# Two recurrent layers with attention: 64-row tiles for layer 0's scores and 32-row chunks for layer 1's masks

**Profile.** One profiled execution on the slowest core, in us unless ns is written; L12 is line 12 of the kernel. 1 busy time (PEld: TensorE's weight loads), 2 busy tenths in 40 slices (PEclk: granted clock), 3 DMA queues, 4 the chain that ended last, 5 costly groups with the idle time before them and its releaser, 6 DMA issues.

```text
span 325.1 us, 5731 instructions; the slowest of 8 cores (319.0 to 325.1 us)
## 1 busy us (share of the span) xinstructions
PE 292.5 (90%) x1942; PEld 182.3 (56%) x1942; DVE 195.9 (60%) x721; ACT 174.4 (54%) x352; POOL 97.2 (30%) x143
## 2 busy tenths in 40 slices
PE   7559989999999989999999898999896989899995
PEld 5248656555767458764656464668463334335464
DVE  2547687737412887688476622768644886864054
ACT  1152377765757445633956278361657445548840
POOL 6100027484766600661855729100200000000000
PEclk9755699999999999999999799999879676976999
DMA  6927071304020222012245000000007000000001
GB/s 154 295 93 191 22 193 48 88 15 117 0 66 2 65 66 69 15 51 68 62 137 191 3 0 4 0 2 1 2 3 258 2 1 3 1 4 0 3 1 65
DMA packets 11884, 19.18 MB, mean 59 GB/s; under 512 B 1488, under 2 KB 4688, under 8 KB 11856
## 3 DMA queue, kind: packets, MB, share of 16 engines
q1 hardware_dynamic: 10848, 16.06, 16.8%
q10 hardware_dynamic: 1008, 2.76, 3.1%
HBM read 5.58 MB, written 0.52 MB: 19 GB/s over the span
## 4 chain that ended last, share of the span: by engine, by line
PE 58%; DVE 12%; ACT 10%; issue 6%; SPq 3%; DMA 3%; POOL 0%; DVEq 0%; ACTq 0%
PE bank L1216 10%; DVE bank L863 7%; PE bank L1162 5%; PE bank L1117 5%; ACT probs L656 5%; PE bank L1270 4%; PE bank L1163 4%; PE bank L1132 4%; PE bank L1320 2%; ACT probs L643 2%; PE bank L1178 2%; SPq L420 2%; PE bank L1200 2%; DVE rowmax L863 2%; PE bank L1232 2%
## 5 line engine op out<-in xcount | busy, mean ns | idle before, releaser
L863 DVE CUSTOM_DVE_ANT_0 bank<-bank,res 128x128 f32<-128x128 f32 (+3 forms) x256 | 117.9, 521 | 44.6 <-PE bank L1132 27.9
L643 ACT ACTIVATE probs<-bank 128x512 f32<-128x512 f32 (+1 forms) x96 | 45.7, 530 | 28.2 <-PE bank L1163 27.6
L656 ACT ACTIVATE probs<-bank 128x384 f32<-128x384 f32 (+1 forms) x96 | 42.4, 538 | 9.3 <-PE bank L1178 9.2
L1162 PE MATMUL bank<-q_two,k_lead 128*128 128x256 f32 (+2 forms) x128 | 43.3, 353 | 3.2 <-DMA q_max<-max_t 1.2
L490 POOL TENSOR_SCALAR_AFFINE_SELECT probs<-probs 128x256 f32<-128x256 f32 x64 | 24.2, 406 | 58.8 <-ACT probs L643 58.8
L1216 PE MATMUL bank<-probs,v 128*64 128x256 f32 (+3 forms) x256 | 41.5, 457 | 0.3 <-ACT probs L643 0.2
L1163 PE MATMUL bank<-q_max,k_rest 128*128 128x256 f32 (+2 forms) x128 | 39.2, 324 | 0.0
L551 ACT ACTIVATE o<-bank 128x512 f32<-128x512 f32 x24 | 14.5, 602 | 35.9 <-PE bank L1216 18.4
L504 POOL TENSOR_TENSOR key_sum<-key_sum,probs 128x512 f32<-128x512 f32 (+1 forms) x32 | 32.2, 1007 | 2.5
L1162 PEld LDWEIGHTS bank<-q_two,k_lead 128*128 128x128 f32 x128 | 24.0, 188 | 12.0 <-issue 5.8
L1117 PE MATMUL bank<-k_lead,q_max 64*128 64x256 f32 (+2 forms) x128 | 24.3, 413 | 7.1 <-DVE k_rest L816 3.5
(11 more groups left out here) (180 smaller groups left out, 431.9 us busy)
## 6 DMA issues: line engine op xcount, KB each, us to landing
q_two<-q_rest SPq DMA_DIRECT2D x32, 128.0 KB, 2.4
q_max<-q_max SPq DMA_DIRECT2D x16, 256.0 KB, 2.4
probs<-stg_dram ACTq DMA_DIRECT2D x2, 512.0 KB, 11.5
probs<-stg_dram SPq DMA_DIRECT2D x2, 512.0 KB, 4.9
q_st<-o SPq DMA_DIRECT2D x3, 256.0 KB, 2.7
k_st<-o SPq DMA_DIRECT2D x3, 256.0 KB, 3.1
q_two<-o SPq DMA_DIRECT2D x3, 256.0 KB, 3.2
q_max<-o SPq DMA_DIRECT2D x3, 256.0 KB, 3.6
```

The lines of the kernel that those rows point to most:

```text
L643: nc.scalar.activation(probs0[:, h % GH, a:b], ps[:, 0:b - a], ACT.Exp, scale=float(D0) ** -0.5).then_inc(drained(stp), 1)
L656: nc.scalar.activation(probs1[i][:, j, a:b], ps[:, 0:b - a], ACT.Exp, scale=float(D1) ** -0.5).then_inc(drained(name), 1)
L863: last = v.tensor_tensor_reduce(ps[:, at:at + w], ps[:, at:at + w], R("maskq")[:, T - w:T], 1.0, -3e38, ALU.add, ALU.max, (rowmax0, rowmax ...
L1162: mm(ps[:, o], k_lead[:, ks], queries(q_two[:, slot(h)], qs), start=True, stop=False)
```

**Timings so far.**

| | before |
|---|---|
| time, median of 3 runs | 325.04 us (324.45 to 326.23) |
| the profiled execution: its own time | 326.84 us |
| the profiled execution: span of the slowest core | 325.1 us (319.0 to 325.1 over the cores) |
| PE busy | 292.5 us (90%), 1942 matmuls |
| PE weight loads busy | 182.3 us (56%) |
| DVE / ACT / POOL busy | 195.9 / 174.4 / 97.2 us |
| chain of waits that ended last, by engine | PE 58%, DVE 12%, ACT 10%, issue 6%, DMA queue and DMA 6% |
| ScalarE copies `q_two<-q_max` | 32, 20.1 us busy |
| DMAs `q_two<-q_rest` / `q_max<-q_max` | 32 of 128 KB / 16 of 256 KB, 2.4 us to landing each |

**Reference program.**

```python
x = L0_attn_x                                   # (16, 512, 128), float32
xn = _layernorm(x)
s = _L0_attn_ref(xn, ...)    # 16 heads of 64; one key/value head of 64 for all, k = v; one null key; causal softmax
g = _silu(_L0_ffn_ref(xn, ...))                 # gated FFN, hidden 384
x = x + s * g
xn = _layernorm(x)
s = _L1_attn_ref(xn, ...)    # 16 heads of 8, causal softmax, projection
g = _silu(_L1_ffn_ref(xn, ...))                 # 64 small networks of 16 relu units
x = x + s * g
```

**Patch.**

- Layer 0's `st` step now stands for a pair of heads and one of three key parts, with two banks. Each span is four products for each head (keys lead x queries lead, keys rest x queries lead, keys lead x queries rest, and a row of -1 x the maxima), each over 64 rows, the two heads of the pair alternating between the lower and the upper half of the rows. `q_two`, `q_max` and the DMAs and copies that filled them are gone; `q_lead`, `q_rest` and `q_tops` hold four pairs each.
- Layer 1's masks are written in four chunks of 32 columns (twice 32 in the last part), each by a 32-row product for each of the four heads.
- `probs0` has room for six heads in place of four.
- The table ORDER is another one; the warming steps in it are now 128x128 float32 products of the identity, and there are more of them.

```diff
-RING = 8
+RING = 4
+PR = 6
...
-def slot(h):
-
-    return h % 2 * (RING // 2) + h % RING // 2
+def slot(p):
+
+    return p % RING
+
+
+def room(i, h):
+
+    return (i * H + h) % PR
...
+    ln.0@0 heat.3.1@0:3 heat.12.0@0:5 warm.6.67@0:2 nx.0@0 cut.0@0 xt.0@0:7 cut.4@0 prep0.0@0:1 kv@0:7 prep0.1@0:2
+    sm.0.0.0@0:70 sm.0.0.1@0:43 sm.0.1.0@0:61 qn@0:5 sm.0.1.1@0:57 cut.1@0 prep0.2@0:4 sm.0.0.2@0:31 sm.0.1.2@0:02
...
+    av1.1.1@0 ffo@0:2 st.1.2.0@0:1637 s1@1:2 st.1.2.1@0:0541 v1@1:6 ex.0@1:0 sm.1.0.0@1:7216 warm.8.69@0:4
+    sm.1.0.1@1:3710 ex.1@1:4 ex.2@1:3 st.1.2.2@0:4562 sm.1.0.2@1:1370 sm.1.1.0@1:6705 ex.3@1:4 mt.1.0@1:2
+    sm.1.1.1@1:1437 sm.1.1.2@1:6051 con.0@1:2 ex.4@1:7 ex.5@1:0 st.1.0.0@1:5132 ex.6@1:4 av1.2.0@0:0 st.1.0.1@1:6357
...
-                names = [stp + (j,) for j in range(GH)] if stp[1] == 1 else [stp]
+                names = [stp + (j,) for j in range(GH if stp[1] == 1 else 2)]
...
-        ident_b, maskk_b = sb("ident_b", [P, P], BF16), sb("maskk_b", [P, P], BF16)
+        ident_b, maskk_b = sb("ident_b", [P, 32], BF16), sb("maskk_b", [P, P // 32, P], BF16)
...
-        k_lead, k_rest = sb("k_lead", [P, T], F32R), sb("k_rest", [P, 2, T], F32R)
+        k_lead, k_rest = sb("k_lead", [P, T], F32R), sb("k_rest", [P, T], F32R)
         v0, s_null = sb("v0", [P, NB, D0]), sb("s_null", [P, H, NB])
-        q_rest = sb("q_rest", [P, 2, T], F32R)
-
-        q_two, q_max = sb("q_two", [P, RING, T], F32R), sb("q_max", [P, RING, T], F32R)
+        q_lead, q_rest = sb("q_lead", [P, RING, T], F32R), sb("q_rest", [P, RING, T], F32R)
+        q_tops, minus = sb("q_tops", [P, RING, T], F32R), sb("minus", [P, P], F32R)
 
         o0 = sb("o0", [P, H // 2, T])
-        probs0 = sb("probs0", [P, GH, 1280])
+        probs0 = sb("probs0", [P, PR, 1280])
...
-                    even, odd, made = slot(2 * p), slot(2 * p + 1), q_top[p % 4]
-                    rest = q_rest[:, p % 2, :].bitcast(F32)
-                    up, low = slice(0, D0), slice(D0, P)
-
-                    sp.wait_ge(drained(stp), after(i, stp))
-                    sp.sem_inc(passed, 1)
-                    sp.dma_start(q_two[low, even, :].bitcast(F32), rest[up]).then_inc(made, 16)
-                    sp.dma_start(q_two[up, odd, :].bitcast(F32), rest[low]).then_inc(made, 16)
-                    sp.dma_start(q_max[:, odd, :].bitcast(F32), q_max[:, even, :].bitcast(F32)).then_inc(q_odd[p % 4], 16)
-
                     if i == 0 and p < 3:
+                        sp.wait_ge(drained(stp), after(i, stp))
+                        sp.sem_inc(passed, 1)
                         late = slice(*STG[("qk", "sel", "exp")[p]])
...
-                            r, row = slot(GH * g + odd), (0 if odd else D0)
-                            sp.dma_start(q_max[row:row + 1, r:r + 2, :].bitcast(F32),
+                            r, row = slot(2 * g), D0 * odd
+                            sp.dma_start(q_tops[row:row + 1, r:r + 2, :].bitcast(F32),
                                          max_t0[8 * odd:8 * odd + 8, g % 2, :].bitcast(F32)).then_inc(q_rows[i][g], 16)
...
-                    even, odd = slot(2 * stp[1]), slot(2 * stp[1] + 1)
-                    copy(q_max[:, even, :], ps[:]).then_inc(lead_made[0], 1)
-
-                    act.wait_ge(lead_made[0], flow.lead[stp, i])
-                    copy(q_two[0:D0, even, :], q_max[0:D0, even, :].bitcast(F32))
-                    copy(q_two[D0:P, odd, :], q_max[D0:P, even, :].bitcast(F32)).then_inc(q_copied, 1)
+                    copy(q_lead[:, slot(stp[1]), :], ps[:]).then_inc(lead_made[0], 1)
...
-                    if u == 0 and (i >= 1 or h >= GH):
-                        act.wait_ge(probs_used, count(i, probs_used, h // GH))
+                    if u == 0 and 2 * (i * H // 2 + p) >= PR:
+                        act.wait_ge(probs_used, (i * H // 2 + p - PR // 2) // 2 + 1)
                     a, b = ((0, 512), (512, 896), (896, 1280))[u]
-                    act.wait_ge(filled(stp), nth(i, stp))
-                    ps = bank(stp)
-                    nc.scalar.activation(probs0[:, h % GH, a:b], ps[:, 0:b - a], ACT.Exp,
-                                         scale=float(D0) ** -0.5).then_inc(drained(stp), 1)
+                    for c in range(2):
+                        name = stp + (c,)
+                        act.wait_ge(filled(name), nth(i, name))
+                        ps = bank(name)
+                        nc.scalar.activation(probs0[:, room(i, 2 * p + c), a:b], ps[:, 0:b - a], ACT.Exp,
+                                             scale=float(D0) ** -0.5).then_inc(drained(name), 1)
                 elif kind == "st":
...
-            def masked(ps, u):
+            def masked(ps, u, c, rows):
 
                 if u < 2:
-                    mm(ps[:, 0:P], maskk_b[:], ident_b[:], start=True, stop=False, skip_group_check=True)
+                    mm(ps[:, 32 * c:32 * c + 32], maskk_b[rows, c], ident_b[rows, :], start=c == 0, stop=False, skip_group_check=True)
                 else:
-                    both_diag = ps[:].rearrange("p (n c) -> p n c", n=2)[:, :, 0:P]
-                    mm(both_diag, maskk_b[:], ident_b[:].unsqueeze(1).broadcast_to([P, 2, P]), start=True, stop=False,
+                    both_diag = ps[:].rearrange("p (n c) -> p n c", n=2)[:, :, 32 * c:32 * c + 32]
+                    mm(both_diag, maskk_b[rows, c], ident_b[rows].unsqueeze(1).broadcast_to([32, 2, 32]), start=c == 0, stop=False,
                        skip_group_check=True)
 
...
-                    pe.wait_ge(wq_cut, 2)
+                    pe.wait_ge(ident_loaded, 16)
                     pe.wait_ge(drained(stp), nth(i, stp))
                     for _ in range(stp[1]):
-                        mm(bank(stp)[:], wq_lead[:, 0], wq_lead[:, 0:NB], start=True, stop=True)
+                        mm(bank(stp)[:, 0:P], ident, ident, start=True, stop=True)
...
-                    h, u = stp[2:]
-                    if i == 0 and h == 0 and u == 0:
+                    p, u = stp[2:]
+                    if i == 0 and p == 0 and u == 0:
                         pe.wait_ge(setup_g, 7)
 
-                    if h % 2 == 0 and u == 0:
-                        p = h // 2
-                        pe.wait_ge(q_top[p % 4], count(i, q_top[p % 4], 2 * (p // 4 + 1)))
-                        pe.wait_ge(q_copied, count(i, q_copied, p + 1))
-                    if h % GH == 0 and u == 0:
-                        pe.wait_ge(q_rows[i][h // GH], 16 * 2)
-                    pe.wait_ge(drained(stp), nth(i, stp))
-                    ps = bank(stp)
+                    if u == 0:
+                        pe.wait_ge(drained("prep0", p), after(i, "prep0", p))
+                        if p % 2 == 0:
+                            pe.wait_ge(q_rows[i][p // 2], 16 * 2)
+                    s = slot(p)
                     for kb in ((0,), (1,), (2, 3))[u]:
                         ks, qs, o = SPANS[kb]
-                        mm(ps[:, o], k_lead[:, ks], queries(q_two[:, slot(h)], qs), start=True, stop=False)
-                        last = mm(ps[:, o], k_rest[:, h % 2, ks], queries(q_max[:, slot(h)], qs), start=False, stop=True)
-                    last.then_inc(filled(stp), 1)
+                        for n, (k, q) in enumerate(((k_lead[:, ks], q_lead), (k_rest[:, ks], q_lead), (k_lead[:, ks], q_rest), (minus[:], q_tops))):
+                            for c in range(2):
+                                name, rows = stp + (c,), slice(D0 * c, D0 * c + D0)
+                                if n == 0 and kb != 3:
+                                    pe.wait_ge(drained(name), nth(i, name))
+                                last = mm(bank(name)[:, o], k[rows], queries(q[rows, s], qs), start=n == 0, stop=n == 3)
+                                if n == 3 and kb != 2:
+                                    last.then_inc(filled(name), 1)
                 elif kind == "st":
                     g, u = stp[2:]
 
                     if u == 0:
                         pe.wait_ge(q1_rows[i][g], 16)
-                    for j in range(GH):
-                        name = stp + (j,)
-                        pe.wait_ge(drained(name), nth(i, name))
-                        masked(bank(name), u)
+                    for c in range(P // 32):
+                        for j in range(GH):
+                            name = stp + (j,)
+                            if c == 0:
+                                pe.wait_ge(drained(name), nth(i, name))
+                            masked(bank(name), u, c, slice(32 * j, 32 * j + 32))
                     for kb in ((0,), (1,), (2, 3))[u]:
                         ks, qs, o = SPANS[kb]
```

More of the change, by code:

```diff
@@ L113 @@
[L113 to L117, removed]
@@ new lines @@
+    sm.0.0.0@0:70 sm.0.0.1@0:43 sm.0.1.0@0:61 qn@0:5 sm.0.1.1@0:57 cut.1@0 prep0.2@0:4 sm.0.0.2@0:31 sm.0.1.2@0:02
+    vs@0:5 max.0.0@0 prep0.3@0:7 gate.0@0:6 sm.0.2.0@0:25 mt.0.0@0:3 null@0:0 sm.0.3.0@0:34 up.0@0:7 st.0.0.0@0:65
```

(69 more changed lines are left out.)

92 lines of the change are left out of this document (23 added, 69 removed).

**Predicted.** The prediction took TensorE to bound the kernel where the change acts. It summed 325.0 - 3.5 (idle time) - 3.5 (tile shape changes) + 2.5 (warming products) = 320.5 us, with a range of 311 to 331 us.

**After the run.** Change in run time: -4.4%.

| | before | after |
|---|---|---|
| time, median | 325.28 us (4 runs) | 311.14 us (4 runs) |
| ratio to before, 95% interval | | 0.9557 (0.9519 to 0.9595) |
| the profiled execution: its own time | 326.84 us | 311.22 us |
| span of the slowest core; median of the dies | 325.1; 321.7 and 322.0 us | 309.5; 308.6 and 308.3 us |
| mean granted clock, median of the dies | 0.910, 0.915 | 0.942, 0.937 |

The kernel before, timed again beside the experiments, took 325.3 to 325.9 us.

The account below looks back on a forecast made before the run.

Parts of the forecast that it names:

- The pair's 64-row products overlap, so the scores keep their time.: Layer 0 scores: four steps of two 64-row products, run at once, take 2.5 us per pair of heads, as before.
- The feared 0.05 us per pair: Layer 0 scores: poor overlap over 256 pairs costs 13 us, about 331 us total; slower by over 0.5% had chance 0.29.
- Some 25 changes of tile shape vanish, which gives 3.5 us.: Layer 0 on TensorE: score and maximum products now share a shape, so perhaps 25 shape changes vanish, saving 3.5 us.
- A third of some 10 us of idle time comes back, 3.5 us.: Layer 0, TensorE: of some 10 us idle in its 205 us, a third is given back, saving 3.5 us.
- The masks give nothing.: Layer 1: sixteen small mask products cost as much as four 256-column ones (0.61 us), less the change of shape.
- The warming products cost 2.5 us net.: Added warming products, sixteen in layer 1 and six at the start, cost some 2.5 us net of clock returned.

**Why the time fell by 14 us and not by 4.5.**

The kernel went from 325.28 to 311.14 us; 320.5 had been forecast, with the right direction and a third of the size.

**The main cause** is the new order of the work together with the room for six heads' probabilities that it uses. The changed kernel with the order of the kernel before (and room for six) took 334.37 us, 23.2 more. With the new order but room for four, and the ten score steps of 48 that then have to stand behind their denominator, the changed kernel took 323.57 us: 12.4 us of the gain are gone, at the same clock. Ahead of a denominator TensorE then stood for GpSimd's addition of the keys (1.67 us in one place, 0 with room for six; 3.5 us over three places), while the next group's scores weren't allowed yet; GpSimd rose from 3% to 9% of the chain of work that ended last, and TensorE's idle time from 24.6 to 32.0 us. Second comes the new start, which is part of the order: with the old start put back alone the kernel took 319.06 us, 7.9 more. None of these stands alone. The new code in the old order took 334.37 us, the old code in the new order with room for four 330.23 us, both slower than the kernel before. So the single effects, each taken from the changed kernel, don't add up to 14.1 us: 12.4 for the room, 7.9 for the start, 3.3 for layer 1's warming products, 2.4 for the masks. Whether an order made for room for four would get some of the 12.4 back was not tried; what is shown is that this order needs the room.

Step by step, as the prediction had it:

- *The pair's 64-row products overlap, so the scores keep their time.* Right: 0.23 us for two of 512 columns, and 46.5 us for all scores against 48.4. The feared 0.05 us per pair didn't come. (By the prediction's own terms it would have made 320.5 + 13 = 333.5 us and not 331.)
- *Some 25 changes of tile shape vanish, which gives 3.5 us.* Wrong in its reason: counted over TensorE's whole timeline, the changes into and out of the 64-row shape went from 82 to 88, because the scores now differ in shape from the products on 128 rows between which they stand. Score and maximum products of layer 0 do have 5.1 us less of their own (70.0 to 64.9), about 1 us of it clock, so the size came near by luck; in one and the same order with room for four they take 67.9 us in the old form and 68.1 in the new one. With the copies and transfers that fell away and the masks, the new code was worth 6.7 us in that order (330.23 to 323.57 us). (The line that 0.43 us was read from ends where a 128-row product starts, so it prices the way out of the shape, not in; the sum of both, 0.3 us, stays.)
- *A third of some 10 us of idle time comes back, 3.5 us.* This is the step that failed; it was the sum's only term for waiting. Total idle time did fall by only 2.3 us (26.9 to 24.6, with 7.0 us of warming products added), so idle time in the trace before was the wrong measure of what order and room can give. The sum had no term for the room at all, whose loss alone costs the changed kernel 12.4 us, and none for the start, worth 7.9 us in the same way. The trace before had shown the start: 3.5 us idle for the rest of the keys, 3.4 us of null product ahead of the first maxima, and a clock of 0.50 from 14 to 30 us (0.68 in the changed kernel).
- *The masks give nothing.* Wrong on TensorE: their own time fell from 14.0 to 6.1 us, since four row tiles work side by side: sixteen products of 32 columns hold the next one back by 0.11 us, sixteen of 64 columns by 0.12, where four 128-row ones of 256 columns took 0.54. In the kernel's time little of that arrives: with 128-row masks put back the kernel took 313.51 us, 2.4 more, and 4.7 us of idle time went.
- *The warming products cost 2.5 us net.* Wrong in sign for the sixteen in layer 1: without them the kernel took 314.42 us, 3.3 more. (The six at the start were not tried alone.) From 230 to 270 us its granted clock was 0.68, against 0.82 with them.

The strongest rival was the clock: its mean rose from 0.910 to 0.942 on the median core of one die, and on TensorE's own timeline the lower clock cost 29.6 us before and 17.9 after, the largest single difference between the two, bought with 7.0 us of warming products. It is a part (the warming products above) but not enough by itself: the kernel with room for four lost no more than 18.9 us to the clock and is 12.4 us slower, and the old code in the new order with room for four lost 19.7 us and is slower than the kernel before, since both idle for 32 to 33 us.

**What to carry to other kernels.**

Ask of every buffer which later step has to wait until it is free, and through how slow an engine that release runs: two more places were worth 4% here, in an order made for them and on a kernel whose TensorE was 88 to 90% busy, as the release ran through GpSimd. An order made for one set of buffers can be worth little under another (here 0.5% with room for four against 4.4% with six); so price code, room and order together, and test each by taking it away from the whole. And look at the first 30 us by themselves: of 8.5 us by which the first maximum product came later, 7.9 were kept to the end in the changed kernel, and about 4 of 6.5 in the old one.

**What the runs showed of the hardware.**

- Pairs of 64-row fp32r products with a weight load each kept one 128-row product's pace, 0.23 us for 512 columns and 0.12 us for 256, through blocks of 24 products.
- Sixteen 32-row products of 32 or 64 columns held TensorE for 0.11 to 0.12 us at full clock, though a row of the profile shows them as 0.27 to 0.29 us; the busy time by line (6.6 and 3.1 us for the masks) overstates them for the same reason, and the time from start to start (6.1 us for both) doesn't.
- One behind another, 512 columns took 0.23 us; sixteen products of 32 columns in four row tiles took half of that.
- Taking away 4.8 us of products that computed nothing made the kernel 3.3 us slower, with the granted clock in that stretch down from 0.82 to 0.68.
